# Expert rows as full tiles of 128 across expert borders, with weights grouped in memory and the first group loaded ahead

## The edit

The 384 slots of a group are read as three tiles of 128 rows instead of four of 96, so a tile may hold rows of two experts. The down product is made in seven pieces of a tile (each three matmuls), 21 matmuls a group in place of 12. VectorE picks, by a constant mask of owners, each row's weight and adds to its token number the offset of its expert's accumulator (three small operations a group); the four accumulators become one buffer, and a group sends three scatters of 128 rows. A scatter waits for the scatters of its own tile and of the neighbouring tiles in the group before. The host lays the weights out by group, so that a load brings one run of memory per partition (6,144 bytes for gate/up, 4,096 for down), two loads a group in place of five. The first group's weights are loaded during the attention stage into buffers of their own, and the stage begins with its rows. To make room, `gT` and the routing rows of the first stage share the memory of the output weights `wo`. The diff, changed lines and what places them:

```diff
@@ -28,7 +28,14 @@
...
+SUM_ROWS = T + CAP
...
+ROW_TILES = EC * CAP // P
+DOWN_PIECES = ((0, 0, 0, 0, 96), (0, 96, 1, 0, 32), (1, 0, 1, 32, 64), (1, 64, 2, 0, 64),
+               (2, 0, 2, 64, 32), (2, 32, 3, 0, 32), (2, 64, 3, 32, 64))
...
@@ -80,6 +87,11 @@
...
+def load_experts(eng, d, n, gu, dn, loaded):
+    eng.dma_start(gu[:, :, :, :], d["gup"][n]).then_inc(loaded, 16)
+    eng.dma_start(dn[:, :, :], d["down"][n]).then_inc(loaded, 16)
 def experts(nc, d, G, sem, sb, ps, tag, moe):
...
@@ -92,48 +104,58 @@
...
-    summed = [s(f"summed{m}") for m in range(ACCS)]
+    summed = [s(f"summed{t}") for t in range(ROW_TILES)]
...
-    ys_act, ys_dve = s("ys_act"), s("ys_dve")
+    ys_act, ys_dve, picked = s("ys_act"), s("ys_dve"), s("picked")
...
-        gu = [sb(f"gu{i}", [P, EC, KD, 2 * INTER], F32, c) for i in range(RING)]
+        gu = [G["gu0"]] + [sb(f"gu{i}", [P, EC, KD, 2 * INTER], F32, c) for i in range(1, RING)]
...
-        dn = [sb(f"dn{i}", [INTER, EC, D], F32, c) for i in range(RING)]
+        dn = [G["dn0"]] + [sb(f"dn{i}", [INTER, EC, D], F32, c) for i in range(1, RING)]
...
-        xs = [sb(f"xs{i}", [CAP, EC, ROW], F32, c) for i in range(XRING)]
-        xT = [sb(f"xT{i}", [P, 2, EC, KD * CAP], F16, c) for i in range(RING)]
+        xs = [sb(f"xs{i}", [P, ROW_TILES, ROW], F32, c) for i in range(XRING)]
+        xT = [sb(f"xT{i}", [P, 2, KD, EC * CAP], F16, c) for i in range(RING)]
+        share = [sb(f"share{i}", [P, ROW_TILES, EC], F32, c) for i in range(2)]
+        gain = [sb(f"gain{i}", [P, ROW_TILES], F32, c) for i in range(XRING)]
+        to_row = [sb(f"to_row{i}", [P, ROW_TILES], U32, c) for i in range(XRING)]
...
-        ys = [sb(f"ys{i}", [CAP, EC, D], F32, c) for i in range(RING)]
-        t_ps = ps("t_ps", [P, EC, SW], F32, c)
+        ys = [sb(f"ys{i}", [P, ROW_TILES, D], F32, c) for i in range(RING)]
+        t_ps = ps("t_ps", [P, KD * EC * CAP], F32, c)
...
-        y_ps = ps("ye_ps", [P, EC, D], F32, c)
-        gu_d = d["gupT"].rearrange("(n m) (k p) o -> n p m k o", m=EC, p=P)
-        dn_d = d["downT"].rearrange("(n m) i o -> n i m o", m=EC)
-        xs_d = d["rows"][moe].rearrange("(n m s) i -> n s m i", m=EC, s=CAP)
-        LOADS = 16 * (EC + 1)
-        def weight_of(n, m):
-            at = D + n * EC + m
-            return xs[n % XRING][:, m, at:at + 1]
+        y_ps = ps("ye_ps", [P, ROW_TILES, D], F32, c)
+        xs_d = d["rows"][moe].rearrange("(n t p) i -> n p t i", t=ROW_TILES, p=P)
+        both = t_ps[:, :].rearrange("p (k c) -> p k c", k=KD)
+        def weights_in(n):
+            i = n % RING
+            if n == 0:
+                return G["ahead"], 32
+            return loaded[i], 32 * (n // RING + (i != 0))
...
         def _(sp):
-            for n in range(NCH):
+            def weights(n):
...
                     sp.wait_ge(w_lo, n - RING + 1)
-                for m in range(EC):
-                    sp.dma_start(gu[i][:, m], gu_d[n, :, m]).then_inc(loaded[i], 16)
-                sp.dma_start(dn[i][:, :, :], dn_d[n]).then_inc(loaded[i], 16)
+                load_experts(sp, d, n, gu[i], dn[i], loaded[i])
+            def rows(n):
                 if n >= XRING:
-                    for m in range(ACCS):
-                        sp.wait_ge(summed[m], 16 * (EC // ACCS) * (n - XRING + 1))
+                    for t in range(ROW_TILES):
+                        sp.wait_ge(summed[t], 16 * (n - XRING + 1))
                 sp.dma_start(xs[n % XRING][:, :, :], xs_d[n]).then_inc(rows_in[n % XRING], 16)
+            rows(0)
+            weights(1)
+            rows(1)
+            for n in range(2, NCH):
+                weights(n)
+                rows(n)
...
         def _(pe):
...
@@ -142,10 +164,9 @@
...
                 if n >= 1:
...
-                for m in range(EC):
+                for t in range(ROW_TILES):
...
-                        last = pe.transpose(t_ps[:, m, k * CAP:(k + 1) * CAP], xs[n % XRING][:, m, k * P:(k + 1) * P],
-                                            G["ident"][0:CAP, 0:CAP])
+                        last = pe.transpose(both[:, k, t * P:(t + 1) * P], xs[n % XRING][:, t, k * P:(k + 1) * P], G["ident"][:, :])
                 last.then_inc(turned, 1)
             def up(n):
...
@@ -170,9 +191,9 @@
                 if n >= 1:
...
-                for m in range(EC):
+                for t, at, m, row, size in DOWN_PIECES:
...
-                        last = pe.matmul(y_ps[0:CAP, m, :], hid_s[i][:, a, m, :], dn_s[i][:, b, m, :],
+                        last = pe.matmul(y_ps[at:at + size, t, :], hid_s[i][:, a, m, row:row + size], dn_s[i][:, b, m, :],
                                          start=a + b == 0, stop=a == 1)
                 last.then_inc(y_mm, 1)
...
@@ -209,8 +230,9 @@
             def out(n):
...
-                for m in range(EC // 2):
-                    last = act.activation(ys[n % RING][:, m, :], y_ps[0:CAP, m, :], ACT.Copy, scale=weight_of(n, m))
+                act.wait_ge(picked, 3 * (n + 1))
+                for t in range(2):
+                    last = act.activation(ys[n % RING][:, t, :], y_ps[:, t, :], ACT.Copy, scale=gain[n % XRING][:, t:t + 1])
                 last.then_inc(ys_act, 1)
...
@@ -239,8 +261,18 @@
             def split_rows(n):
...
-                dve.tensor_tensor(xT[i][:, 1, :, :], t_ps[:, :, 0:KD * CAP], xT[i][:, 0, :, :],
+                dve.tensor_tensor(xT[i][:, 1, :, :], both, xT[i][:, 0, :, :],
                                   ALU.subtract).then_inc(xT_lo, 1)
+            def pick(n):
+                x = n % XRING
+                dve.wait_ge(rows_in[x], 16 * (n // XRING + 1))
+                at = D + n * EC
+                dve.tensor_tensor(share[n % 2][:, :, :], xs[x][:, :, at:at + EC], G["owner"][:, :, :], ALU.mult).then_inc(picked, 1)
+                dve.tensor_tensor(to_row[x][:, :], xs[x][:, :, D + E].bitcast(I32), G["offset"][:, :], ALU.add).then_inc(picked, 1)
+                dve.wait_ge(picked, 3 * n + 2)
+                dve.tensor_reduce(gain[x][:, :], share[n % 2][:, :, :], X, ALU.add).then_inc(picked, 1)
             def split_up(n):
...
@@ -256,8 +288,8 @@
             def out(n):
...
-                for m in range(EC // 2, EC):
-                    last = dve.tensor_scalar(ys[n % RING][:, m, :], y_ps[0:CAP, m, :], weight_of(n, m), None, ALU.mult)
+                for t in range(2, ROW_TILES):
+                    last = dve.tensor_scalar(ys[n % RING][:, t, :], y_ps[:, t, :], gain[n % XRING][:, t:t + 1], None, ALU.mult)
                 last.then_inc(ys_dve, 1)
...
@@ -273,6 +305,7 @@
...
+                pick(n)
...
                 if n >= 1:
...
@@ -286,22 +319,21 @@
             for n in range(NCH):
-                for m in range(EC):
-                    e = n * EC + m
-                    if m == 0:
+                for t in range(ROW_TILES):
+                    if t == 0:
...
-                    if m == EC // 2:
+                        pool.wait_ge(picked, 3 * (n + 1))
+                    if t == 2:
...
-                    acc = e % ACCS
-                    if e >= ACCS:
-                        pool.wait_ge(summed[acc], 16 * (e // ACCS))
+                    if n:
+                        for before in range(max(0, t - 1), min(ROW_TILES, t + 2)):
+                            pool.wait_ge(summed[before], 16 * n)
                     pool.indirect_dma_start(
-                        out=d["sums"][moe][acc],
-                        out_offset=bass.IndirectOffsetOnAxis(ap=xs[n % XRING][:, m, D + E:D + E + 1].bitcast(U32), axis=0),
-                        in_=ys[n % RING][:, m, :], in_offset=None, bounds_check=T + CAP - 1, oob_is_err=True,
-                        compute_op=ALU.add).then_inc(summed[acc], 16)
-            for acc in range(ACCS):
-                pool.wait_ge(summed[acc], 16 * E // ACCS)
+                        out=d["all_sums"][moe], out_offset=bass.IndirectOffsetOnAxis(ap=to_row[n % XRING][:, t:t + 1], axis=0),
+                        in_=ys[n % RING][:, t, :], in_offset=None, bounds_check=ACCS * SUM_ROWS - 1, oob_is_err=True,
+                        compute_op=ALU.add).then_inc(summed[t], 16)
+            for t in range(ROW_TILES):
+                pool.wait_ge(summed[t], 16 * NCH)
 def combine(nc, d, G, sem, sb, tag, moe, out):
...
@@ -540,10 +573,12 @@
...
-        gT = sb("gT", [P, KD, 2, S], F16, c)
+        late_home = sb("late_home", [P, H * D], F32, c)
+        wo = late_home[:, :].rearrange("p (h o) -> p h o", h=H)
+        rows = [late_home[:, i * TPB * ROW:(i + 1) * TPB * ROW].rearrange("p (j i) -> p j i", j=TPB) for i in range(2)]
+        gT = late_home[:, 2 * TPB * ROW:2 * TPB * ROW + KD * S].bitcast(F16).rearrange("p (k a s) -> p k a s", k=KD, a=2)
...
-        wo = sb("wo_raw", [P, H, D], F32, c)
...
@@ -677,6 +711,8 @@
...
+                if m == NP - 6:
+                    load_experts(sp, d, 0, G["gu0"], G["dn0"], G["ahead"])
...
@@ -1425,6 +1466,10 @@
...
             def sides(n):
```

(38 more changed lines are left out.)

## The program it belongs to

```python
top_v, top_i = jax.lax.top_k(probs, 8)            # per group of tokens, 48 kept experts
top_v = top_v / jnp.sum(top_v, axis=-1, keepdims=True)
...
xb = jnp.zeros((E, CAP + 1, H)).at[flat_e, pos_c].set(x[tok])[:, :CAP]   # E=48, CAP=96, H=256
gu = jnp.einsum('ech,eoh->eco', xb, gate_up_proj)                        # 2*96 columns
g, u = jnp.split(gu, 2, axis=-1)
h = jax.nn.silu(g) * u
out = jnp.einsum('eci,ehi->ech', h, down_proj)
...
final = jnp.zeros_like(x).at[tok].add(y * w[:, None])
```

## Baseline

| what | before |
|---|---|
| median of 3 runs (lowest to highest) | 1514.41 us (1514.13 to 1515.84) |
| the profiled execution, its span | 1514.23 us, 1512.5 us |
| granted clock of TensorE, mean of the span | 0.886 |
| busy over the span: PE, DVE, ACT, POOL | 75%, 73%, 45%, 44% |
| scatters that add, in each experts' stage | 48, 78.1 and 77.4 us busy |
| bytes moved by DMA | 211.65 MB, 140 GB/s |

### Its profile

How to read it: one execution, slowest core, us unless ns; L and a number is a source line. 1 busy time by engine, 2 the same in 40 slices (tenths; PEclk the granted TensorE clock), 3 DMA queues, 4 the chain that set the end, 5 groups by cost and what they waited for, 6 DMA issues and landing times. The chain is left out here.

```text
span 1512.5 us, 28040 instructions
## 1 busy us (share of the span) xinstructions
PE 1130.2 (75%) x10132; PEld 789.4 (52%) x10132; DVE 1100.9 (73%) x2529; ACT 684.2 (45%) x1729; POOL 664.8 (44%) x899
## 2 busy tenths in 40 slices
PE   3898888888776426624898998999999999625640
PEld 2555555554443326522565665666666666525640
DVE  6598989998886546615898786878887778536625
ACT  2454555555443235513655544454555454225520
POOL 2254545546877107751433223345555432105770
PEclk8899999999997657866999999999999999958765
DMA  8198655765566079943775498667744434259958
GB/s 244 40 207 168 165 122 136 147 129 134 137 135 137 2 176 205 230 56 111 157 161 115 74 173 195 145 154 185 149 104 98 79 71 71 53 136 201 241 76 278
DMA packets 474030, 211.65 MB, mean 140 GB/s; under 512 B 352965, under 2 KB 471283, under 8 KB 473888
## 3 DMA queue, kind: packets, MB, share of 16 engines
q1 hardware_dynamic: 456848, 188.49, 56.9%
q0 software_dynamic: 14976, 20.81, 7.3%
q10 hardware_dynamic: 2064, 0.52, 0.2%
HBM read 74.04 MB, written 54.33 MB: 85 GB/s over the span
## 5 line engine op out<-in xcount | busy, mean ns | idle before, releaser
L915 ACT ACTIVATE p<-s_ps,nmax 128x512 f32<-128x512 f32 (+3 forms) x256 | 131.8, 526 | 171.8 <-DVE nmax L1072 171.8
L1842 ACT ACTIVATE p_<-s_ps_,nmax_ 128x512 f32<-128x512 f32 (+3 forms) x256 | 131.7, 526 | 117.3 <-DVE nmax_ L1927 115.8
L1392 POOL TENSOR_SCALAR p_hl<-p,rinv 128x512 f16<-128x512 f32 (+3 forms) x256 | 173.1, 676 | 22.1
L2124 POOL TENSOR_SCALAR p_hl_<-p_,rinv_ 128x512 f16<-128x512 f32 (+3 forms) x256 | 160.4, 626 | 22.1
L2122 POOL TENSOR_SCALAR rinv_s_<-rinv_ 128x4 f32<-128x4 f32 x64 | 14.9, 233 | 331.8 <-DVE rinv_ L1932 301.4
L1086 DVE SCALAR_TENSOR_TENSOR p_hl<-p,rinv_s,p_hl 128x512 f16<-128x512 f32 (+3 forms) x256 | 147.8, 627 | 17.1 <-POOL p_hl L1392 17.1
L811 PE MATMUL s_ps<-kT,qT 128*128 128x512 f16 (+3 forms) x768 | 141.0, 313 | 24.3 <-ACT p L915 22.6
L1941 DVE SCALAR_TENSOR_TENSOR p_hl_<-p_,rinv_s_,p_hl_ 128x512 f16<-128x512 f32 (+3 forms) x256 | 139.6, 567 | 7.0 <-POOL p_hl_ L2124 7.0
L1710 PE MATMUL s_ps_<-kTh,qT_ 128*128 128x512 f16 (+3 forms) x768 | 129.2, 299 | 7.0 <-DVE kTh L1921 7.0
L1724 PE MATMUL o_ps_<-pT,v 128*128 128x512 f16 (+3 forms) x768 | 116.3, 302 | 15.8 <-issue 11.1
L1072 DVE TENSOR_REDUCE nmax<-s_ps 128x1 f32<-128x512 f32 (+3 forms) x256 | 107.3, 477 | 8.1 <-PE s_ps L811 7.6
(11 more groups left out here) (277 smaller groups left out, 2532.1 us busy)
## 6 DMA issues: line engine op xcount, KB each, us to landing
sums<-blank_sums SPq DMA_DIRECT2D x32, 512.0 KB, 3.5
rows<-blank_rows SPq DMA_DIRECT2D x8, 1386.0 KB, 9.6
gu<-gupT SPq DMA_DIRECT2D x48, 192.0 KB
gu_<-gupT SPq DMA_DIRECT2D x48, 192.0 KB, 6.2
sums_sb<-sums SPq DMA_DIRECT2D x16, 512.0 KB, 5.9
y<-sums SPq DMA_DIRECT2D x16, 512.0 KB, 8.7
xs<-rows SPq DMA_DIRECT2D x12, 462.0 KB, 5.2
xs_<-rows SPq DMA_DIRECT2D x12, 462.0 KB, 5.3
```

The costliest lines, as they stand in the source:

```text
L915: act.activation(p_tile(n, i), s_ps[:, Q_AT[i]:Q_AT[i] + (i + 1) * P], ACT.Exp, bias=nmax[par][:, i:i + 1], accum_out=total[par][:, i:i + ...
L1392: pool.tensor_scalar(split_part(n, i, 0), p_tile(n, i), rinv[par][:, i:i + 1], P_SCALE, ALU.mult, ALU.mult).then_inc(hi_pool, 1)
L1842: act.activation(p[par][:, Q_AT[i]:Q_AT[i] + cols], s_ps[:, Q_AT[i]:Q_AT[i] + cols], ACT.Exp, bias=nmax[par][:, i:i + 1], accum_out=total[ ...
L2124: pool.tensor_scalar(split_part(n, i, 0), p[par][:, Q_AT[i]:Q_AT[i] + (i + 1) * P], rinv[par][:, i:i + 1], P_SCALE, ALU.mult, ALU.mult).th ...
```

## On the chip

Run time went down by 1.3%.

The changed kernel takes 1493.78 us (median of 4 runs, 1492.94 to 1497.27) against 1514.27 us before; the ratio is 0.9868, with a 95% interval of 0.985 to 0.9886. That is 20.5 us faster. Predicted were 1477 us and 37 us of gain: the time lies inside the range of 1455 to 1497, near its slow end, and the gain is little more than half of the forecast.

The account below looks back on a forecast made before the run. Each experts' stage was taken as bound by late first rows, groups every 8.4 us and GpSimd's lagging scatters. Savings of 10 + 8.5 = 18.5 us a stage, twice 37 us, gave 1477 us, range 1455 to 1497.

Parts of the forecast that it names:

- the first scatters: In each experts' stage, the first scatter was to come 10 us earlier.
- the groups behind them: After the first scatter of each experts' stage, 8.5 us were to be saved.
- The start: Experts' stage entry: rows first and weights already there start first transposes 6 to 7 us earlier, first scatter 10 us.
- The price of a scatter: GpSimd per stage: 36 scatters need 62 us if the price is fixed, 79 us if it goes with rows.
- The lag at the end: End of each experts' stage: scatters go on 27 us after TensorE's last rows; this shrinks by some 8 to 10 us.
- the groups' pace: Experts' stage: groups come every 8.4 us, each waiting for its rows; estimated at 7.5 us after the change.
- The rival: Scatters wait for one two sends back, not four: groups take 10.7 us, kernel 1533 us; chance of slower 0.06.
- Larger loads: Weights in the experts' stages: two long-run loads replacing five small-run ones lighten DMA, estimated 7.5 us a group.
- Small costs: Experts' stages: VectorE busy 53 and TensorE 56 of 102 us, so picks and nine further matmuls a group mostly fit.

## Review

### Why the prediction was right on the head and wrong on the scatters

**The main cause.** The change makes the kernel 20.5 us faster (1514.27 to 1493.78 us), because the first scatter of each experts' stage comes 8.7 and 9.7 us sooner after the stage's first load (this time is called the head below). The run of scatters behind it, which was to become shorter with 36 scatters in place of 48, did not: 96.7 and 99.5 us before, 97.6 and 96.2 us after. With the first group's weights loaded in the stage again, ahead of the rows, the kernel took 1505.5 us, and the heads went back from 24.2 and 22.9 to 30.7 and 26.7 us, by 6.5 and 3.8 us. With the old layout of the weights alone put back they grew by 0.9 and 1.6 us, with the old tiles alone by 2.7 and 1.8 us. The three together are 17.3 of the 18.4 us (one profiled execution of each kernel).

That the time fell into the range is in part luck: of the 37 us forecast, 20 stood for the first scatters, of which 18.4 came, and 17 for the groups behind them, of which 2.4 came. The range had room for one of the two to fail.

**The start: right.** The prediction took 10 us off the first scatter, by rows asked for first and weights that are there already; measured from the first load it was 8.7 and 9.7 us, and the first transposes came 5.6 us earlier (6 to 7 were forecast). Not forecast was that the first stage begins 1.6 us later, so that its first scatter is 7.1 us earlier on the clock. With the first weights loaded in the stage again its first load still came at 540.6 us, against 538.3 before and 539.9 after the change, so loading them ahead is not the cause; what is stays open.

**The price of a scatter: near the fixed end by the median, not by the sum.** The prediction left open whether a scatter of 128 rows costs as one of 96 or a third more: 62 or 79 us of GpSimd a stage. The median went from 1.42 to 1.55 us. But while loads ran many scatters took 2 to 3 us, and the mean of the first stage went from 77.4 / 48 = 1.61 to 67.9 / 36 = 1.89 us. With the 0.30 us of issue, 36 of them make 79 us, the upper of the two sums.

**The lag at the end: the step that failed.** The prediction took either sum to lie under the groups' pace, and concluded that GpSimd would lag no longer behind TensorE and that 8 to 10 us a stage would be saved. The lag did not shrink: from TensorE's last transposes to the start of the last scatter it was 667.9 - 641.3 = 26.6 us before and 661.75 - 632.06 = 29.7 us after. (The 98 us that the prediction read up to the last scatter's start run to its end; to the start it is 96.7 us.) It counted the work of GpSimd, not its waits for landings; a scatter has landed when its semaphore says that its rows are added. These are the scatters of the first stage before and after, busy us and mean ns, then the engine's idle us and what ended them, with the first scatter before in between:

```profile
L298 POOL DMA_INDIRECT sums<-ys,xs x48 | 77.4, 1613 | 69.4 <-ACT ys L213 54.6 <-issue 9.7 <-DMA sums<-ys,xs 5.2
...
571.22 1.68 POOL L298 DMA_INDIRECT sums<-ys,xs  x1 [48.78 <-ACT ys L213]
...
L331 POOL DMA_INDIRECT sums<-ys,to_row x36 | 67.9, 1887 | 71.3 <-DVE gain L275 40.1 <-DMA sums<-ys,to_row 24.5 <-issue 6.4
```

GpSimd's work fell by 9.5 us (77.4 to 67.9), and its idle time between first and last scatter rose from 69.4 - 48.8 = 20.6 us to 71.3 - 40.1 = 31.2 us, by 10.6 us. These are a group under load and the last ones in the timeline of GpSimd after the change:

```profile
610.22 1.55 POOL L331 DMA_INDIRECT sums<-ys,to_row  x1 [2.52 <-DMA sums<-ys,to_row]
612.07 2.82 POOL L331 DMA_INDIRECT sums<-ys,to_row  x1 [0.30 <-issue]
615.19 2.04 POOL L331 DMA_INDIRECT sums<-ys,to_row  x1 [0.30 <-issue]
619.95 2.21 POOL L331 DMA_INDIRECT sums<-ys,to_row  x1 [2.72 <-DMA sums<-ys,to_row]
...
651.51 1.55 POOL L331 DMA_INDIRECT sums<-ys,to_row  x1 [1.23 <-DMA sums<-ys,to_row]
653.36 1.55 POOL L331 DMA_INDIRECT sums<-ys,to_row  x1 [0.30 <-issue]
655.21 1.55 POOL L331 DMA_INDIRECT sums<-ys,to_row  x1 [0.30 <-issue]
658.04 1.55 POOL L331 DMA_INDIRECT sums<-ys,to_row  x1 [1.27 <-DMA sums<-ys,to_row]
```

A group's first scatter waits for the second of the group before, two sends back. Under load that one started at 612.07 and its waiter at 619.95, 7.9 us later; at the end, with no loads left, it took 658.04 - 653.36 = 4.7 us. A group of scatters takes this time and one send more: 619.95 - 610.22 = 9.7 us under load, 658.04 - 651.51 = 6.5 us at the end, and (658.04 - 564.13) / 11 = 8.5 us on average, where the prediction had 7.5 us without a row behind it. Before the change a scatter waited for the one four sends back, and waits for landings held GpSimd for 5.2 and 8.2 us a stage; after it, for 24.5 and 23.6 us. The saved scatters turned into waits. Two runs show it from both sides. With a single wait more, on the scatter sent last, the kernel took 1514.55 us and the runs of scatters grew by 8.5 and 11.7 us; with the neighbours' waits taken away by accumulators of each tile's own (and the third tile's sums left out of the output), it took 1483.62 us and the runs shrank by 6.6 and 5.4 us. The second of these also moves rows to other memory; the first changes waits alone. With the old tiles and four scatters beside the new start and layout the runs were 96.5 and 94.5 us, no longer than with three.

The Trainium skill ("Perfetto Trace Analysis", section "DMA Instruction — SWDGE (GPSIMD)") states that the end which the profile gives for such an instruction is when its descriptors are made, not when the data has moved. The trace agrees: the scatters of the last group above are busy for 1.55 us, and waiters started 4.7 to 7.9 us after the scatter they waited for. The Trainium skill ("DMA: Bandwidth & Descriptors", section "Anatomy of one DMA — SWDGE (gpsimd) path") puts about 2 us of fixed cost mostly on the confirmation that the last byte has landed. Here the shortest landing was 3.7 us, more than that, for adding scatters of 128 KB.

**The rival: its mechanism was at work, its price was not.** The prediction named as the other side that a scatter waits for one sent two sends earlier instead of four, and priced it at 10.7 us a group for landings of 9.0 us. This wait did set the pace, but in the rows above it ended after 4.7 to 7.9 us, and the groups came every 8.5 us: it took back what the saved scatters had given, and little more.

**Larger loads: right in kind, for another reason.** The prediction expected them to lighten DMA, and put it into the groups' pace. Before the first scatter, with its share full, DMA moved 306 GB/s in place of 240, but larger loads alone did not bring that: it was 262 with the old layout alone put back and 265 with the old tiles alone. With the old layout put back alone the kernel took 1510.49 us, 16.7 us more, and the waits for landed scatters grew from 24.5 and 23.6 to 33.3 and 35.0 us: the scatters' runs were 101.5 and 103.8 us, longer than before the change. With the new layout the runs stay about as long as before the change, in spite of the new waits.

So the parts do not add up: start 12 us, layout 17 us and tiles 7 us (the last not clear of its interval) are 36 us, more than the 20.5 us measured: parts of the change are worth more where the others are in place.

**Small costs: right.** The 21 down matmuls took 2.27 us where 12 took 1.48 us, both at a granted clock of 1.00, and the three picks of VectorE about 0.16 us each; the busy time of TensorE in the 102 us of scatters rose by 3 us (at a mean granted clock of 0.80 in place of 0.76), and that of VectorE fell by 1.5 us.

### What to carry to other kernels

Before the number of transfers that depend on each other is cut, write down for each which one it waits for, before and after, and how many sends lie between; compare that distance, times the time of a send, with the landing under load. Here two sends of about 2.2 us stood against landings with waiters 4.7 to 7.9 us later, and a quarter fewer transfers made no shorter run. Read landings from the start of a transfer to the start of its waiter in the loaded stretch, and the price of a send from its mean there, not from a median. And where a stage starts with loads, what its first instruction needs should be asked for first, and the rest ahead of the stage: that was the part that came as forecast here.

### What had not been expected of the hardware

- An adding scatter of 128 rows kept GpSimd busy for 1.55 us in the median and one of 96 rows for 1.42 us, a third more rows for 9% more time; by the mean of the first stage it was 1.89 and 1.61 us, 17% more.
- Before the first scatter, with its share full, DMA moved 306 GB/s with weights in runs of 6,144 and 4,096 bytes and rows in tiles of 128. It moved 262 with weights in five loads of 768- and 1,024-byte runs, 265 with rows in tiles of 96, and 240 in the kernel before, which has both. With the small runs of weights the waits for landed scatters were 9 and 11 us a stage longer.
- Ten more clearing transfers in the first attention stage went with a first experts' load 11 us later; without them it came back to within 1.6 us of the changed kernel's.
